# Latent attention on one core: the value products move from two quarters of TensorE to all four

## The chip, the cores and the metric

The program runs on one core of a Trainium2 chip. The metric is the device time of one execution in microseconds; the kernel before was timed three times, and the median counts. The engines are named PE (TensorE, with PEld for its weight loads), DVE (VectorE), ACT (ScalarE), POOL (GpSimd) and SP (SyncE, which here issues transfers).

## The reference, cut to what matters

A decoder of two layers on 128 sequences of 64 tokens with 128 features. Each layer is attention, cross-attention and a mixture of experts, with a residual and a layer norm behind each. Only the attention of the second layer is touched, with 16 heads and 64 latents a head:

```python
q = (x @ Wq + bq).reshape(B, T, 16, 8)
k = (x @ Wk + bk).reshape(B, T, 16, 64)
v = (x @ Wv + bv).reshape(B, T, 16, 64)
att = softmax(causal(einsum('bthl,bshl->bhts', q @ Wc, k) / sqrt(64)))
y = einsum('bhts,bshl->bthl', att, v).reshape(B, T, 16 * 64)
return y @ Wo + bo
```

The second einsum is what the change is about: for each of 128 sequences and 16 heads a product of a 64x64 matrix of weights with 64x64 values.

## The kernel before, in words

The six parts of the decoder run one after the other, each as a block of its own with its own buffers in SBUF and PSUM. The function `latent_attention` (from L1700) is the fourth.

It goes through 64 tiles of 128 tokens, and a tile holds two sequences, b = 0 on partitions 0 to 63 and b = 1 on partitions 64 to 127. Eight tiles make a group; the queries, keys and transposed inputs of the next group are prepared in "items" during the first six tiles of a group (none in the last group). Every engine has its own program, and the order of the work on each is written out by hand; semaphores tie them together. The middle 32 tiles run in a hardware loop, the first 16 and the last 16 are written out.

What PE does in the turn of tile t (`group`, L2253):

- `scores(t)` (L2183): puts the causal mask and the products of queries and keys into the two PSUM banks `score[t % 2]`. It waits until DVE has emptied these banks, which held the values of tile t - 2 (`scaled`, L2188).
- in odd turns an item, then `outputs(t - 3)` (L2243, 16 instructions), the first half of `transpose_o(t - 2)` (L2233) and of `project_v(t + 1)` (L2175).
- `transpose_max(t)` (L2201), a small transpose of the row maxima into the bank `extra`, which DVE reads in `spread_max` (L2062); its first half signals `mc_done`, its second `lower_done`.
- `values(t - 1)` (L2218): the value products, described below. Its last product signals `av_done`.
- `lower_scores(t)` (L2210), which subtracts the maxima in PSUM, after which ACT takes the exponential (L2004), the second half of `transpose_o(t - 2)` and of `project_v(t + 1)`, and in even turns an item.

Each value product has the weights of the softmax as its stationary operand, 64 rows by 64 columns, and the values with a column of ones as its moving operand, 64 rows by 65 columns. The operands lie on the 64 partitions of their sequence, so b chooses the upper or lower half of PE's rows; the partitions that the result is written to choose the left or right half of its columns. A product in f32 is two LDWEIGHTS and two MATMUL instructions, so the 32 products of a tile are 64 pairs. In the kernel before, sequence b writes to partitions 64b to 64b + 63, so only the quarters (rows 0 to 63, columns 0 to 63) and (rows 64 to 127, columns 64 to 127) are used, in turns. The heads are held in three places (`HEADS_OF`, L1696): heads 0 to 6 in the first score bank, 7 to 13 in the second, 14 and 15 in the bank `extra`. Those of `extra` come last, after a wait for `mc_done` (L2224), since DVE reads the maxima out of the same bank.

DVE then computes reciprocals of the ones column and multiplies (`scale`, L2073: three reciprocals and three products, those of `extra` first) into `o_sb`, whose rows are (sequence, query). PE transposes `o_sb` two heads at a time into `o_turned` (eight transposes a tile, four in each call), ACT copies the bank to `oT` (`copy_oT`, L1991), and `outputs` multiplies the eight chunks of `oT` with the eight chunks of Wo. DVE adds the residual and collects the moments; POOL normalises a whole group at once; SP places queries and keys, loads and stores.

Of the kernel before, what the change touches and what calls it, by code (L numbers as in the profile page):

```python
# [13 lines left out]
ACT = mybir.ActivationFunctionType  # L14
# [7 lines left out]
H, HD = 16, 8  # L22
P = 128
# [4 lines left out]
HALF = T // 2  # L28
# [17 lines left out]
def positive(v):  # L46

    return not isinstance(v, int) or v > 0
# [1645 lines left out]
LATENT = 64  # L1694
VCOLS = LATENT + 1
HEADS_OF = (range(0, 7), range(7, 14), range(14, 16))  # L1696
# [3 lines left out]
def latent_attention(nc, c, tag, x_in, x_out, w):  # L1700
# [7 lines left out]
    with ExitStack() as ctx:  # L1708
        def sb(name, shape, dt=F32):
            return ctx.enter_context(nc.sbuf_tensor(f"{tag}_{name}", shape, dt))  # L1710

        def ps(name, shape):
            return ctx.enter_context(nc.psum_tensor(f"{tag}_{name}", shape, F32))

        sem = ctx.enter_context(Semaphores(nc, tag))
# [15 lines left out]
        v_sb = sb("v", [P, 4, H, VCOLS])  # L1731
        prob = sb("prob", [P, 2, H, S])
        mt = sb("mt", [P, 32])
        mc = sb("mc", [64, 32], BF16)
        lower = sb("lower", [P, 2, 32, 32], BF16)
        recip = sb("recip", [P, H])
        o_sb = sb("o", [P, 2, H, LATENT])
        oT = sb("oT", [P, WO_CHUNKS, P])
        x_res = sb("x_res", [P, 2, T, P])
        y = sb("y", [P, 2, T, P])  # L1740
# [6 lines left out]
        o_turned = ps("o_turned", [P, 512])  # L1747
        extra = ps("extra", [P, 512])
        last_heads = extra[:, 0:2 * VCOLS].rearrange("p (h d) -> p h d", d=VCOLS)
# [3 lines left out]
        def values_of(t2, g):  # L1753

            if g == 2:
                return last_heads
            return score[t2][:, g, 0:7 * VCOLS].rearrange("p (h d) -> p h d", d=VCOLS)
# [10 lines left out]
        recip_done, scaled, res_done, stat_done, mv_done = map(sem, (  # L1768
            "recip_done", "scaled", "res_done", "stat_done", "mv_done"))
        res_biased, eps_done, rstd_done, ln_done = map(sem, ("res_biased", "eps_done", "rstd_done", "ln_done"))  # L1770

        passed = sem("passed")

        QPLACE, KPLACE = 12, 3
        PARTS = ((q_hi, q_lo, q_hi), (k_hi, k_hi, k_lo))
# [2 lines left out]
        with ExitStack() as part:  # L1778
# [3 lines left out]
            wq = tmp("wq", [P, P])  # L1782

            wk, wkT = y[:, 0, :, :], oT[:, :, :]
            wv = o_sb[:, 0, :, :].rearrange("p h d -> p (h d)")
            bv_w = x_sb[:, 1, :, :]
            wc2 = tmp("wc2", [HD, 2, LATENT])
            wcT = tmp("wcT", [P, 2, HD])
# [175 lines left out]
        def _(act):  # L1964
# [26 lines left out]
            def copy_oT(t, k):  # L1991
                act.wait_ge(ot_ps, 2 * t + k + 1)
                if k == 0 and positive(t):
                    act.wait_ge(y_done, t)
                nc.scalar.activation(oT[:, 4 * k:4 * k + 4, :].rearrange("p c q -> p (c q)"), o_turned[:, :], ACT.Copy)\  # L1995
                  .then_inc(ot_sb, 1)

            def exp(t, t2, slot, more_v):

                act.wait_ge(low_done, t + 1)  # L2000
                if positive(t - 1):
                    act.wait_ge(av_done, t - 1)
                s = score[t2][:, :, :].rearrange("p a (h q) -> p (a h) q", q=S)
                nc.scalar.activation(prob[:, t2, :, :], s, ACT.Exp).then_inc(prob_ok, 1)  # L2004
                if positive(t - 1):
                    copy_oT(t - 2, 1)
                if more_v:
                    copy_v(t + 1, slot, 1)
# [24 lines left out]
            for t in (TILES - 2, TILES - 1):  # L2033
                for k in range(2):
                    copy_oT(t, k)

        @block.vector
        def _(dve):
# [34 lines left out]
            def scale(t, t2):  # L2073

                dve.wait_ge(av_done, t + 1)
                if positive(t):
                    dve.wait_ge(scaled, 3 * t)
                if positive(t - 1):
                    dve.wait_ge(ot_ps, 2 * t - 2)
                for g in (2, 0, 1):  # L2080
                    nc.vector.reciprocal(recip[:, HEADS_OF[g].start:HEADS_OF[g].stop],
                                         values_of(t2, g)[:, :, LATENT]).then_inc(recip_done, 1)
                dve.wait_ge(recip_done, 3 * t + 3)
                for g in (2, 0, 1):
                    a, b = HEADS_OF[g].start, HEADS_OF[g].stop
                    nc.vector.tensor_tensor(o_sb[:, t2, a:b, :], values_of(t2, g)[:, :, 0:LATENT],  # L2086
                                            recip[:, a:b].unsqueeze(2).to_broadcast([P, b - a, LATENT]), ALU.mult)\
                      .then_inc(scaled, 1)

            def residual(t, r, n, i, u):  # L2090
# [65 lines left out]
        def _(pe):  # L2156
# [61 lines left out]
            def values(t, t2, slot, maxima):  # L2218
                pe.wait_ge(prob_ok, t + 1)
                pe.wait_ge(v_ok, 2 * t + 2)  # L2220
                pe.sem_inc(passed, 1)
                for first, second in ((0, 1), (1, 0), (2, 2)):
                    if first == 2:
                        pe.wait_ge(mc_done, maxima)  # L2224
                        pe.sem_inc(passed, 1)
                    for j in range(len(HEADS_OF[first])):
                        for b, g in enumerate((first, second)):
                            h, own = HEADS_OF[g].start + j, slice(64 * b, 64 * b + 64)
                            ins = nc.tensor.matmul(values_of(t2, g)[own, j, :], prob[own, t2, h, :], v_sb[own, slot, h, :],  # L2229
                                                   start=True, stop=True)  # L2230
                ins.then_inc(av_done, 1)

            def transpose_o(t, t2, k):  # L2233
                pe.wait_ge(scaled, 3 * t + 3)
                if positive(2 * t + k):
                    pe.wait_ge(ot_sb, 2 * t + k)
                for m in range(HALF):
                    h = 2 * (HALF * k + m)
                    ins = nc.tensor.transpose(o_turned[:, P * m:P * m + P],  # L2239
                                              o_sb[:, t2, h:h + 2, :].rearrange("p h d -> p (h d)"), c.ident[:, :])  # L2240
                ins.then_inc(ot_ps, 1)

            def outputs(t, last=False):  # L2243
# [517 lines left out]
def decoder_kernel(nc, a, out):  # L2761

    def weights(prefix):
        return {name[len(prefix):]: ap for name, ap in a.items() if name.startswith(prefix)}

    def tokens(name):
        return nc.dram_tensor(name, [B * S, D], F32, kind="Internal").ap()

    x0, ctx_in = (a[n].rearrange("b s d -> (b s) d") for n in ("x", "ctx_1024"))
    x1, x2, x3, x4, x5 = (tokens(f"after_{n}") for n in ("l0_attn", "l0_xattn", "l0_ffn", "l1_attn", "l1_xattn"))  # L2770
    with ExitStack() as ctx:
        c = Constants(nc, ctx)
        make_constants(nc, c)
        linear_attention(nc, c, "l0_attn", x0, x1, weights("L0_attn_"))
        cross_attention(nc, c, "l0_xattn", x1, ctx_in, x2, weights("L0_xattn_"), causal=True)
        moe_layer(nc, c, "l0_ffn", x2, x3, weights("L0_ffn_"))
        latent_attention(nc, c, "l1_attn", x3, x4, weights("L1_attn_"))
        cross_attention(nc, c, "l1_xattn", x4, ctx_in, x5, weights("L1_xattn_"), causal=False)
        top1_experts(nc, c, "l1_ffn", x5, out.rearrange("b s d -> (b s) d"), weights("L1_ffn_"))
# [19 lines left out]
```

## Time and profile before

| | us |
|---|---|
| three runs | 1845.44, 1847.72, 1851.83 |
| median | 1847.72 |
| the profiled execution | 1853.89 |
| its span, first to last instruction | 1852.2 |
| PE busy in the span | 1437.4 |
| DVE busy | 1106.2 |
| ACT busy | 686.8 |
| POOL busy | 529.9 |

An engine's busy time is a sum over its instructions, overlaps counted once. The profile's page gives it for the whole span, which has six parts with different limits; the views by stretch and the timeline give it for the latent attention alone, about 755 to 1330 us of the span. In a timeline row the first number is the start, the second the time from the first start to the last end of the instructions that were merged into it (xN says how many), and the bracket says how long the engine was idle before it and what ended that.

### The profile page before, as it was taken

The page shows a single profiled execution, that of the slowest core. Times are in us where ns is not written, and L with a number is a line of the kernel's source. Part 1 is how long each engine was busy: PE and PEld are TensorE (multiplying, and loading weights), DVE is VectorE, ACT ScalarE, POOL GpSimd, SP SyncE. Part 2 cuts the span into 40 slices and gives each one's busy share as a digit, 9 for nine tenths or more (in the row PEclk, how much of TensorE's full clock was granted, in tenths as well). Part 3 has the DMA queues.
Part 4 walks back from the last instruction along what each step waited for, and adds up shares of the span by engine and source line. Part 5 has one row for each costly group of instructions (what it writes and reads, how often), then busy time and mean ns, then how long its engine had stood idle before and what let it go on. Part 6 is the DMA issues. An engine that isn't in the chain of part 4 may idle for free. (4 is left out here: it accounts for less than half of the span.)

```text
span 1852.2 us, 43175 instructions
## 1 busy us (share of the span) xinstructions
PE 1437.4 (78%) x16469; PEld 999.7 (54%) x16469; DVE 1106.2 (60%) x2895; ACT 686.8 (37%) x1042; POOL 529.9 (29%) x571
## 2 busy tenths in 40 slices
PE   3898468888829373599999999999558777746997
PEld 1676335454428252377777667777435444424665
DVE  5888446776748542356556455555436677754675
ACT  1333146555512110344434344343236555522231
POOL 4577500422434202002022022021100243241565
PEclk9999789999965555799999999999869999976898
DMA  1122344555425301222122121120045455432221
GB/s 45 46 85 69 87 88 104 156 136 128 117 76 171 114 1 57 66 47 52 31 59 52 31 58 41 30 59 13 19 104 124 116 152 140 110 93 64 82 88 58
DMA packets 204946, 146.78 MB, mean 79 GB/s; under 512 B 18724, under 2 KB 177667, under 8 KB 204772
## 3 DMA queue, kind: packets, MB, share of 16 engines
q1 hardware_dynamic: 162660, 122.45, 26.4%
q10 hardware_dynamic: 41600, 20.97, 4.0%
q8 instruction: 131, 2.15, 0.5%
q0 software_dynamic: 512, 0.85, 0.2%
q14 instruction: 43, 0.35, 0.1%
HBM read 70.51 MB, written 26.74 MB: 53 GB/s over the span
## 5 line engine op out<-in xcount | busy, mean ns | idle before, releaser
L538 DVE TRANSPOSE_TENSOR_REDUCE l_xattn_mt<-l_xattn_score 128x32 f32<-128x1024 f32 x128 | 159.1, 1243 | 99.5 <-PE l_xattn_score L692 98.0
L479 ACT ACTIVATE l_xattn_prob<-l_xattn_score 128x1024 f32<-128x1024 f32 x128 | 131.0, 1024 | 182.2 <-PE l_xattn_score L707 182.2
L1995 ACT ACTIVATE l_attn_oT<-l_attn_o_turned 128x512 f32<-128x512 f32 x128 | 76.1, 594 | 167.6 <-PE l_attn_o_turned L2239 167.6
L2250 PE MATMUL l_attn_extra<-l_attn_wo,l_attn_oT 128*128 128x128 f32 x1024 | 130.6, 281 | 2.5 <-ACT l_attn_oT L1995 1.9
L1940 POOL TENSOR_SCALAR l_attn_var_eps<-l_attn_mv 128x8 f32<-128x8 f32 x8 | 2.0, 250 | 449.3 <-DVE l_attn_mv L2109 449.3
L2250 PEld LDWEIGHTS l_attn_extra<-l_attn_wo,l_attn_oT 128*128 128x128 f32 x1024 | 121.7, 193 | 13.6 <-issue 8.3
L2058 DVE TRANSPOSE_TENSOR_REDUCE l_attn_mt<-l_attn_score 128x32 f32<-128x1024 f32 x64 | 80.0, 1251 | 73.8 <-PE l_attn_score L2196 73.8
L2229 PE MATMUL l_attn_score<-l_attn_v,l_attn_prob 64*64 64x65 f32 x3584 | 118.4, 219 | 0.0
L2004 ACT ACTIVATE l_attn_prob<-l_attn_score 128x1024 f32<-128x1024 f32 x64 | 65.6, 1024 | 139.1 <-PE l_attn_score L2213 139.1
L2229 PEld LDWEIGHTS l_attn_score<-l_attn_v,l_attn_prob 64*64 64x64 f32 x3584 | 109.6, 134 | 6.0 <-issue 0.2
L692 PE MATMUL l_xattn_score<-q_st,k_st 128*64 128x256 f16 x1024 | 86.7, 295 | 30.4 <-DMA k_st<-l_xattn_k_lo 22.0
L707 PE MATMUL l_xattn_score<-l_xattn_lower,of_own 128*128 128x512 bf16 x256 | 83.5, 410 | 25.9 <-DVE l_xattn_lower L549 24.9
L415 POOL TENSOR_SCALAR l_xattn_var_eps<-l_xattn_mv 128x8 f32<-128x8 f32 x16 | 9.7, 609 | 318.0 <-DVE l_xattn_mv L584 318.0
L549 DVE TENSOR_TENSOR l_xattn_lower<-l_xattn_mc,neg_own 64x1024 bf16<-64x1024 bf16 x128 | 96.5, 754 | 4.4
L423 POOL TENSOR_SCALAR l_xattn_y<-l_xattn_y,l_xattn_mv,l_xattn_rstd 128x128 f32<-128x128 f32 x112 | 94.5, 855 | 2.6 <-POOL l_xattn_rstd L417 2.6
L722 PE MATMUL l_xattn_av_ps<-l_xattn_prob,l_xattn_v_st 128*32 128x64 f32 x4096 | 88.8, 225 | 2.6 <-ACT l_xattn_prob L479 2.2
L1988 ACT ACTIVATE l_attn_v<-l_attn_bank 128x512 f32<-128x512 f32 x128 | 76.8, 600 | 22.3 <-PE l_attn_bank L2181 19.1
L692 PEld LDWEIGHTS l_xattn_score<-q_st,k_st 128*64 128x64 f16 x1024 | 48.6, 114 | 66.7 <-issue 49.3
L408 POOL TENSOR_TENSOR l_xattn_x_res<-l_xattn_x_res,l_xattn_bo_all 128x1024 f32<-128x1024 f32 x16 | 38.0, 2374 | 160.1 <-DMA l_xattn_x_res<-after_l_attn 159.7
L2239 PE MATMUL l_attn_o_turned<-ident,l_attn_o 128*128 128x128 f32 x512 | 77.0, 273 | 0.8 <-ACT l_attn_oT L1995 0.8
L722 PEld LDWEIGHTS l_xattn_av_ps<-l_xattn_prob,l_xattn_v_st 128*32 128x32 f32 x4096 | 69.0, 112 | 10.5 <-ACT l_xattn_prob L479 6.0
L2086 DVE TENSOR_TENSOR l_attn_o<-l_attn_score,l_attn_recip 128x448 f32<-128x448 f32 x128 | 73.3, 614 | 0.0
(359 smaller groups left out, 3274.1 us busy)
## 6 DMA issues: line engine op xcount, KB each, us to landing
q_st<-l_xattn_q_hi SPq DMA_DIRECT2D x128, 64.0 KB
k_st<-l_xattn_k_hi SPq DMA_DIRECT2D x32, 256.0 KB, 4.9
l_xattn_num<-l_xattn_av SPq DMA_DIRECT2D x32, 256.0 KB, 5.0
l_xattn_x_res<-after_l_attn ACTq DMA_DIRECT2D x16, 512.0 KB, 4.0
l_xattn_rec<-l_xattn_recs SPq DMA_DIRECT2D x64, 128.0 KB
after_l_xattn<-l_xattn_y SPq DMA_DIRECT2D x16, 512.0 KB, 6.6
l_ffn_x<-after_l_xattn SPq DMA_DIRECT2D x32, 256.0 KB, 2.9
l_xattn_x<-after_l_attn ACTq DMA_DIRECT2D x12, 512.0 KB, 5.2
```

The source lines that it names most:

```text
L423: nc.gpsimd.tensor_scalar(y[:, t, :], y[:, t, :], mv[:, t, 0:1], rstd[:, t:t + 1], ALU.subtract, ALU.mult).then_inc(ln_done, 1)
L479: nc.scalar.activation(prob[:, t2, :], score[t2][:, :, :].rearrange("p a c -> p (a c)"), ACT.Exp)\
L538: nc.vector.tensor_reduce(mt[:, :], score[t2][:, :, :].rearrange("p a (c q) -> p (a c) q", q=32), AX.X, ALU.max, apply_transpose=True).the ...
L549: nc.vector.tensor_tensor(lower[0:64, t2, :, :], mc[:, :].unsqueeze(1).to_broadcast([64, 32, 32]), c.neg_own[0:64, :, :], ALU.mult).then_i ...
L692: ins = nc.tensor.matmul(s[64 * b:64 * b + 64, f // 2, 256 * (f % 2):256 * (f % 2) + 256], k_st[:, u, f, tok], q_st[:, u, f, :, tok], star ...
L707: ins = nc.tensor.matmul(score[t2][:, half, :], c.of_own[:, :], lower[:, t2, 16 * half:16 * half + 16, :].rearrange("p a q -> p (a q)"), s ...
L722: ins = nc.tensor.matmul(av_ps[32 * qd:32 * qd + 32, j, :], v_st[:, u, r, h, :], prob[:, r % 2, S * h:S * h + S], start=True, stop=True)
L1988: nc.scalar.activation(v_sb[:, slot, 8 * k:8 * k + 8, 0:LATENT], bank[k][:, :].rearrange("p (h d) -> p h d", d=LATENT), ACT.Copy).then_inc ...
L2058: nc.vector.tensor_reduce(mt[:, :], score[t2][:, :, :].rearrange("p a (c q) -> p (a c) q", q=32), AX.X, ALU.max, apply_transpose=True).the ...
L2229: ins = nc.tensor.matmul(values_of(t2, g)[own, j, :], prob[own, t2, h, :], v_sb[own, slot, h, :], start=True, stop=True)
L2239: ins = nc.tensor.transpose(o_turned[:, P * m:P * m + P], o_sb[:, t2, h:h + 2, :].rearrange("p h d -> p (h d)"), c.ident[:, :])
L2250: ins = nc.tensor.matmul(y_ps, oT[:, m, :], wo[:, m, :], start=(m == 0), stop=(m == WO_CHUNKS - 1))
```

## The change

The value products are spread over all four quarters. The result of a head goes to the partitions of its half of the heads: heads 0 to 7 to partitions 0 to 63, heads 8 to 15 to partitions 64 to 127. Sequence b goes to bank b of the score pair, for the first seven heads of each half (j = 0 to 6). For each j, four products follow each other: half 0 of b = 0 and b = 1, then half 1 of b = 0 and b = 1. The eighth head of each half (j = 7) goes to `extra`, at place b.

Both sequences would write the same partitions of `extra`, so these products are split: those of b = 0 come between j = 4 and j = 5, after the wait for `mc_done`, which stands before them, and signal a new semaphore `last_first`; those of b = 1 come at the very end, after a new wait for `last_first`. The number of products is the same.

`o_sb` is now held as (sequence, half, head in the half, latent) with rows (half, query), `recip` likewise. The reciprocals and products of DVE have the same sizes and the same number. A transpose now takes two heads of one sequence and both halves, and its 128 columns of output are written as two runs of 64, 256 columns apart. `copy_oT` writes two runs of 256 columns in place of one of 512.

```diff
-        recip = sb("recip", [P, H])
-        o_sb = sb("o", [P, 2, H, LATENT])
+        recip = sb("recip", [P, 2, H // 2])
+        o_sb = sb("o", [P, 2, 2, H // 2, LATENT])
...
-                nc.scalar.activation(oT[:, 4 * k:4 * k + 4, :].rearrange("p c q -> p (c q)"), o_turned[:, :], ACT.Copy)\
+                nc.scalar.activation(oT[:, :, :].rearrange("p (h c) q -> p h c q", h=2)[:, :, 2 * k:2 * k + 2, :], o_turned[:, :].rearrange("p (h c q) -> p h c q", h=2, c=2), ACT.Copy)\
...
-                for g in (2, 0, 1):
-                    nc.vector.reciprocal(recip[:, HEADS_OF[g].start:HEADS_OF[g].stop],
-                                         values_of(t2, g)[:, :, LATENT]).then_inc(recip_done, 1)
+                for g, r_of in ((2, recip[:, :, 7]), (0, recip[:, 0, 0:7]), (1, recip[:, 1, 0:7])):
+                    nc.vector.reciprocal(r_of, values_of(t2, g)[:, :, LATENT]).then_inc(recip_done, 1)
...
-                for first, second in ((0, 1), (1, 0), (2, 2)):
-                    if first == 2:
+                def head(out, j, half, b):
+                    own = slice(64 * b, 64 * b + 64)
+                    return nc.tensor.matmul(out[64 * half:64 * half + 64, :], prob[own, t2, 8 * half + j, :],
+                                            v_sb[own, slot, 8 * half + j, :], start=True, stop=True)
+
+                for j in range(7):
+                    if j == 5:
                         pe.wait_ge(mc_done, maxima)
                         pe.sem_inc(passed, 1)
-                    for j in range(len(HEADS_OF[first])):
-                        for b, g in enumerate((first, second)):
-                            h, own = HEADS_OF[g].start + j, slice(64 * b, 64 * b + 64)
-                            ins = nc.tensor.matmul(values_of(t2, g)[own, j, :], prob[own, t2, h, :], v_sb[own, slot, h, :],
-                                                   start=True, stop=True)
+                        for half in range(2):
+                            ins = head(last_heads[:, 0, :], 7, half, 0)
+                        ins.then_inc(last_first, 1)
+                    for half in range(2):
+                        for b in range(2):
+                            head(values_of(t2, b)[:, j, :], j, half, b)
+                pe.wait_ge(last_first, t + 1)
+                pe.sem_inc(passed, 1)
+                for half in range(2):
+                    ins = head(last_heads[:, 1, :], 7, half, 1)
                 ins.then_inc(av_done, 1)
...
-                    h = 2 * (HALF * k + m)
-                    ins = nc.tensor.transpose(o_turned[:, P * m:P * m + P],
-                                              o_sb[:, t2, h:h + 2, :].rearrange("p h d -> p (h d)"), c.ident[:, :])
+                    h, b = 2 * ((HALF * k + m) // 2), m % 2
+                    ins = nc.tensor.transpose(turned_to[:, :, m // 2, b, :],
+                                              o_sb[:, t2, b, h:h + 2, :].rearrange("p h d -> p (h d)"), c.ident[:, :])
```

## Rows read from the trace of the kernel before

**Rows 1.** The page: span, busy time of each engine, granted clock in 40 slices.
```profile
span 1852.2 us, 43175 instructions
PE 1437.4 (78%) x16469; PEld 999.7 (54%) x16469; DVE 1106.2 (60%) x2895; ACT 686.8 (37%) x1042; POOL 529.9 (29%) x571
PEclk9999789999965555799999999999869999976898
```
**Rows 2.** Windows of the stage: stretch, length, busy time and instructions of each engine, clock.
```profile
755.00:1330.00 575.00, 543.02 (x7174) 398.39 (x7174) 315.12 (x810) 230.50 (x361) 76.05 (x86) 0.98 0.19 41
790.00:1040.00 250.00, 240.74 (x3229) 177.06 (x3223) 141.54 (x364) 103.82 (x164) 34.72 (x38) 1.00 0.22 48
```
**Rows 3.** Timeline of PE in a turn without an item: start, length, instructions, idle before.
```profile
961.94 1.85 PE L2229 MATMUL l_attn_score<-l_attn_v,l_attn_prob 64*64 64x65 f32 x56
963.62 0.40 PE L2229 MATMUL l_attn_extra<-l_attn_v,l_attn_prob 64*64 64x65 f32 x8
963.96 0.60 PE L2213 MATMUL l_attn_score<-l_attn_lower,of_own 128*128 128x512 bf16 x2
964.40 0.60 PE L2239 MATMUL l_attn_o_turned<-ident,l_attn_o 128*128 128x128 f32 x4
...
965.27 0.38 PE L2181 MATMUL l_attn_bank<-l_attn_wv_s,l_attn_xT_lo 128*128 128x512 f16 x1
966.05 0.60 PE L2191 MATMUL l_attn_score<-causal,ident_b 128*128 128x512 bf16 x2 [0.40 <-DVE l_attn_o L2086]
...
967.14 2.05 PE L2250 MATMUL l_attn_extra<-l_attn_wo,l_attn_oT 128*128 128x128 f32 x16
```
**Rows 4.** Timeline of DVE in the same turn.
```profile
962.06 0.22 DVE L2067 TENSOR_REDUCE l_attn_mc<-l_attn_extra 64x32 bf16<-64x64 f32 x1 [1.04 <-PE l_attn_extra L2206]
962.31 0.68 DVE L2070 TENSOR_TENSOR l_attn_lower<-l_attn_mc,neg_own 64x1024 bf16<-64x1024 bf16 x1
964.26 0.17 DVE L2081 RECIPROCAL l_attn_recip<-l_attn_extra 128x2 f32<-128x2 f32 x1 [1.27 <-PE l_attn_extra L2229]
...
964.85 1.14 DVE L2086 TENSOR_TENSOR l_attn_o<-l_attn_score,l_attn_recip 128x448 f32<-128x448 f32 x2
```
**Rows 5.** Timeline of ACT in the same turn.
```profile
964.60 1.02 ACT L2004 ACTIVATE l_attn_prob<-l_attn_score 128x1024 f32<-128x1024 f32 x1 [2.19 <-PE l_attn_score L2213]
965.52 0.59 ACT L1995 ACTIVATE l_attn_oT<-l_attn_o_turned 128x512 f32<-128x512 f32 x1
```
**Rows 6.** Waits of 820 to 1035 us: who for whom, us in total, times, longest.
```profile
DVE l_attn_recip L2081 <- PE l_attn_extra L2229: 30.0, 25, 1.3
...
PEld l_attn_score L2191 <- DVE l_attn_o L2086: 12.9, 20, 0.9
...
PE l_attn_score L2191 <- DVE l_attn_o L2086: 5.0, 15, 0.4
```
**Rows 7.** Timeline of PE, then of DVE, around a turn that follows an item.
```profile
939.78 0.38 PE L2170 MATMUL l_attn_bank<-l_attn_xT_hi,l_attn_wk_s 128*128 128x512 f16 x1
940.00 0.59 PE L2191 MATMUL l_attn_score<-causal,ident_b 128*128 128x512 bf16 x2
...
944.94 1.85 PE L2229 MATMUL l_attn_score<-l_attn_v,l_attn_prob 64*64 64x65 f32 x56
...
945.06 0.22 DVE L2067 TENSOR_REDUCE l_attn_mc<-l_attn_extra 64x32 bf16<-64x64 f32 x1 [0.38 <-PE l_attn_extra L2206]
```
**Rows 8.** All value products of the kernel: duration min/median/max, first and last start.
```profile
L2229 PE MATMUL l_attn_score<-l_attn_v,l_attn_prob x3584: 216/218/268, 773.9 to 1319.1; 64*64 64x65 f32 x200
L2229 PE MATMUL l_attn_extra<-l_attn_v,l_attn_prob x512: 216/218/219, 775.6 to 1319.3; 64*64 64x65 f32 x171
```
**Rows 9.** Timeline of PE in the cross-attention: its value products.
```profile
1500.83 0.64 PE L722 MATMUL l_xattn_av_ps<-l_xattn_prob,l_xattn_v_st 128*32 128x64 f32 x32
...
1503.77 0.65 PE L722 MATMUL l_xattn_av_ps<-l_xattn_prob,l_xattn_v_st 128*32 128x64 f32 x32
```
**Rows 10.** The page: two copies of ACT, into one run and into runs of 64.
```profile
L1995 ACT ACTIVATE l_attn_oT<-l_attn_o_turned 128x512 f32<-128x512 f32 x128 | 76.1, 594 | 167.6 <-PE l_attn_o_turned L2239 167.6
...
L1988 ACT ACTIVATE l_attn_v<-l_attn_bank 128x512 f32<-128x512 f32 x128 | 76.8, 600 | 22.3 <-PE l_attn_bank L2181 19.1
```
**Rows 11.** Timeline of PE where the hardware loop turns back.
```profile
1038.96 0.60 PE L2191 MATMUL l_attn_score<-causal,ident_b 128*128 128x512 bf16 x2 [3.65 <-issue]
```

More of the change, by code:

```diff
@@ L1770, in latent_attention @@
         res_biased, eps_done, rstd_done, ln_done = map(sem, ("res_biased", "eps_done", "rstd_done", "ln_done"))
-        passed = sem("passed")
+        passed, last_first = sem("passed"), sem("last_first")
         QPLACE, KPLACE = 12, 3
@@ L1784, in latent_attention @@
             wk, wkT = y[:, 0, :, :], oT[:, :, :]
-            wv = o_sb[:, 0, :, :].rearrange("p h d -> p (h d)")
+            wv = o_sb[:, 0, :, :, :].rearrange("p b h d -> p (b h d)")
             bv_w = x_sb[:, 1, :, :]
@@ L2079, in scale @@
                     dve.wait_ge(ot_ps, 2 * t - 2)
-                for g in (2, 0, 1):
-                    nc.vector.reciprocal(recip[:, HEADS_OF[g].start:HEADS_OF[g].stop],
-                                         values_of(t2, g)[:, :, LATENT]).then_inc(recip_done, 1)
+                for g, r_of in ((2, recip[:, :, 7]), (0, recip[:, 0, 0:7]), (1, recip[:, 1, 0:7])):
+                    nc.vector.reciprocal(r_of, values_of(t2, g)[:, :, LATENT]).then_inc(recip_done, 1)
                 dve.wait_ge(recip_done, 3 * t + 3)
[L2084 to L2087, printed above, removed]
+                for g, o_of, r_of in ((2, o_sb[:, t2, :, 7, :], recip[:, :, 7]),
+                                      (0, o_sb[:, t2, 0, 0:7, :], recip[:, 0, 0:7]),
+                                      (1, o_sb[:, t2, 1, 0:7, :], recip[:, 1, 0:7])):
+                    nc.vector.tensor_tensor(o_of, values_of(t2, g)[:, :, 0:LATENT],
+                                            r_of.unsqueeze(2).to_broadcast([P, 2 if g == 2 else 7, LATENT]), ALU.mult)\
                       .then_inc(scaled, 1)
@@ L2221, in values @@
                 pe.sem_inc(passed, 1)
-                for first, second in ((0, 1), (1, 0), (2, 2)):
-                    if first == 2:
+                def head(out, j, half, b):
[4 more added lines that the diff above has]
+                    if j == 5:
                         pe.wait_ge(mc_done, maxima)
                         pe.sem_inc(passed, 1)
-                    for j in range(len(HEADS_OF[first])):
-                        for b, g in enumerate((first, second)):
-                            h, own = HEADS_OF[g].start + j, slice(64 * b, 64 * b + 64)
-                            ins = nc.tensor.matmul(values_of(t2, g)[own, j, :], prob[own, t2, h, :], v_sb[own, slot, h, :],
-                                                   start=True, stop=True)
+                        for half in range(2):
[8 more added lines that the diff above has]
+                    ins = head(last_heads[:, 1, :], 7, half, 1)
                 ins.then_inc(av_done, 1)
+            turned_to = o_turned[:, :].rearrange("p (h c b q) -> p h c b q", h=2, c=2, b=2)
             def transpose_o(t, t2, k):
```

## The prediction

> **What bounds the kernel now.** The page comes first: PE is the busiest engine, with 1437.4 of 1852.2 us [rows 1]. The change touches only one of six parts, so the windows come next: in the stretch of the latent attention PE is busy 543 of 575 us, and in its steady part 240.7 of 250, at a granted clock of 1.00, which is the level of 2.4 GHz; DVE has 141.5 and ACT 103.8 [rows 2]. This stage is bound by PE's program, and time taken from it counts if nothing else is late in its place.
>
> The third view is the timeline of one turn. I read it as a ring with two pieces. From the first value product (961.94) to the first instruction of the next scores (966.05) are 4.11 us; from there to the next values are the outputs, transposes and projections, which do not depend on when the values end. In the first piece PE works until about 965.65 and then stands idle for 0.40 us, ended by DVE's product L2086 [rows 3]. So the chain that closes the piece is not PE alone: last value product, ended about 964.02; DVE's first reciprocal at 964.26, 0.24 later; DVE's last product, ended 965.99 [rows 4]; next scores 0.06 later. In the waits DVE stands idle for the value products in each of the 25 turns of 820 to 1035 us, 1.2 us each, and PE then stands idle for DVE's result in 15 of them [rows 6]. Where an item fills PE behind the values, PE goes from it into the scores without a pause [rows 7]. In both kinds of turn the value products are on the path: either PE's own work follows them, or DVE's scaling follows them and PE follows that. What is taken from them is taken from the turn.
>
> **The part that pays: the spacing of the products.** The 56 and 8 instructions of L2229 start at 961.94 and the last ends at 964.02; one lasts 218 ns [rows 8], so the last starts 1.86 us after the first, 29.6 ns a step over 63 steps. One instruction is much longer than a step, so they overlap, and a quarter gets one every 59 ns, since two quarters take turns. With four quarters and the same 59 ns for each, a step is 14.8 ns. The nearest row for four at a time is the cross-attention's: 32 instructions of 64 columns, on four blocks of 32 columns, take 0.64 us from first start to last end, so (0.64 - 0.22) / 31 = 13.6 ns a step [rows 8, 9]. The bounds of the step are 13.6 ns (that row) and 29.6 ns (no gain at all); I take 14.8, next to the row with four at a time. 63 steps make 0.93 us.
>
> The trace shows products on different columns and the same rows at once (the cross-attention), and on different rows and different columns at once (L2229 before). It does not show different rows with the same columns, which the change needs for every pair b = 0 and b = 1. That is the largest unknown, and the third and fourth case below are its price.
>
> TensorE has to be handed 128 instructions in this time, against 64 in the cross-attention's row. The Trainium skill, TensorE: Matmul & The Clock Gate, section "Wait — 56ns, not 53.3ns?", says that matmuls never start closer together than about 25 ns however few columns they have. By that page the step would be 25 ns, the tile would save 0.29 us and the kernel 18 us, to about 1829. The row of the cross-attention shows 13.6 ns [rows 9], so here the measurement speaks against it.
>
> **The added wait.** The wait for `last_first` stands before the last two products (four instructions). Behind it in PE's queue are these, `lower_scores`, the transposes, `project_v` and the scores; DVE's reciprocals wait for the products, ACT's exponential for `lower_scores`. The signal comes from the 44th of 64 instructions; 16 follow it and cover 16 x 14.8 = 0.24 us. The signal itself needs the 0.218 us of the product plus a reaction, 0.06 us (DVE to PE) to 0.24 (PE to DVE, in the loop). So the pause lies between 0.218 + 0.06 - 0.24 = 0.04 and 0.218 + 0.24 - 0.24 = 0.22 us, and up to 0.1 more, since PE loads its next weights ahead and can't load past the wait; I take 0.20. The stretch from first to last start then is 0.93 + 0.20 = 1.13 us where it was 1.86: 0.73 us saved in each tile.
>
> **The moved wait.** `mc_done` now stands before the 41st instruction in place of the 57th, with 24 behind it where there were 8. DVE's reduction ends 0.34 us after the first product (962.28 against 961.94), in the turn with an item too (945.28 against 944.94) [rows 3, 4, 7]. The 40 instructions ahead take 0.59 us. Cover is left, 0.25 us; I cost it at nothing. If DVE's reduction came later than that, the difference would be paid in full.
>
> **What is late next.** `lower_scores` needs DVE's L2070, which ends 962.99, 1.05 us after the first product. After the change the products' last start is at 1.13 and `lower_scores` can follow at 1.13 + 0.16 (963.96 against the last start 963.80) = 1.29 us. It is not late, by 0.24 us; this also caps what could be saved at 2.02 - 1.1 = 0.9 us a tile. DVE's scaling keeps its 0.24 + 1.73 us behind the last product and moves with it, and so does PE's pause of 0.40. ACT's copy L1995 ends 966.11, 0.06 after the scores start, and its reader, `outputs`, starts at 967.14 [rows 3, 5]. That copy hangs on the exponential, which hangs on `lower_scores`, so it moves forward too. The exponential ends 965.62 and is needed by the next values, several us later.
>
> **Edits costed at nothing.** DVE's six instructions keep their sizes. ACT's copy in two runs: a copy into runs of 64 has 600 ns where the one into a single run has 594 [rows 10]; 0.006 us, beside PE's work. The eight transposes keep their reads and write two runs; PE's f32 instructions stream their columns in the same number. No row shows such an output; below nothing it can't be, and if each cost one more step of 14.8 ns it would be 0.12 us a tile, 8 us in all. SP and POOL have no new work. The gap of 3.65 us at the loop's turn [rows 11] stays.
>
> **The sum.** 64 tiles x 0.73 us = 47 us. It counts in the first and the last tile as well, as both have scaling and outputs behind them. From the profiled 1853.9 us that leaves 1807; the profile lay 6.2 us above the median of the runs, so the median comes to 1801. The other five parts don't change; their granted clock moves in and out of its upper level [rows 1], and a shift in time may move a few us either way.
>
> **The cases.**
> - *Four quarters run at once* (the sum above). Its own range: 0.9 us a tile saved, by the cap, gives 58 us and 1790. At the other end a step of 16.5 ns, a pause of 0.3 us and 8 us for the transposes give 1.34 us, so 0.52 a tile and 25 us: 1822. Chance 0.73.
> - *The supply of instructions gives out.* 64 instructions wait ready when the values begin, as in the cross-attention's row, and the second half leaves at the step seen now. 32 x 14.8 + 32 x 29.6 ns = 1.42 us, with no pause, as then the 16 instructions cover 0.47 us. It saves 0.44 a tile, 28 us: 1820. For it: no row shows 128 in a row faster than 29.6 ns. Against: the gain needs 2 x 14.8, and nothing in the windows shows PE waiting for its own issue at L2229. Chance 0.11.
> - *Rows that share columns take turns.* Then two quarters of the four run at once, as now; the step is 29.6 ns, the pause is covered, and the time is 1848. For it: the missing row. Chance 0.09.
> - *Slower: a turn between rows on the same columns costs a whole drain.* Place: each step from b = 0 to b = 1 on the same partitions. If no two instructions overlap, the step is the quarter's 59 ns: 63 x 0.059 = 3.7 us where there were 1.86, 1.86 x 64 = 119 us more, 1967. It decides from a step of 29.6 ns on; at 35 ns it would be 22 us. Against: two row halves already run at once on different columns. Chance 0.07.
>
> About 0.3% (5.5 us) is what a measurement of this kernel can tell from no change. The first two cases are faster by more, 0.84; the third is the same, 0.09; the fourth is slower, 0.07. The range of 1788 to 1838 holds the first two cases with their ends, and leaves out the third and fourth, 0.16.
>
> **What would show it.** In the timeline after, the value products of a turn should start within about 1.1 us of each other, in four groups: 40 instructions, 4, 16, 4, with a pause of about 0.2 us before the last. A length of 1.86 us would be the third case, an even stretch that slows in its second half the second. DVE's wait for the value products should fall from 1.27 to about 0.5 us, the idle 0.40 before the scores should stay, and the turn should come down from 8.5 to about 7.8 us. If the idle before `lower_scores` ended by L2070 shows up, the cap was reached. If the turn shortens less than the values do, a wait that I called covered was not.

## The result and the profile after

The changed kernel takes 1806.3 us (median of four runs, 1803.9 to 1808.8) where the kernel before takes 1849.8 in the same comparison: a ratio of 0.9767, 95% interval 0.9748 to 0.9786, 43 us faster. The forecast was 1801, in a range of 1788 to 1838.

The page of the kernel after, span and busy times, against [rows 1]:

```profile
span 1802.2 us, 43054 instructions
PE 1351.5 (75%) x16284; PEld 950.8 (53%) x16469; DVE 1106.6 (61%) x2895; ACT 686.9 (38%) x1042; POOL 530.7 (29%) x571
PEclk9999779999975555699999999999779999976998
```

The span is 50 us shorter, PE's busy time 86 us, and the other engines' busy times are the same within a microsecond. The 86 us are not all a gain: 16284 matmul records stand against 16469 weight loads, so 185 matmuls have no record, 63 of them at L2213 (65 records for 128 weight loads). A missing record shows as idle time that isn't there, as will be seen at L2213.

The windows of the stage after, a steady stretch, against [rows 2]:

```profile
790.00:1000.00 210.00, 200.70 (x2953) 145.48 (x2971) 131.91 (x338) 96.64 (x153) 34.64 (x38) 1.00 0.23 53
```

PE is busy 0.956 of the time, before 0.963, at the same upper level of the clock (2.4 GHz). The stage is still PE's.

The timeline of PE after, in a turn without an item, from the value products to those of the next turn, against [rows 3]:

```profile
932.39 0.81 PE L2224 MATMUL l_attn_score<-l_attn_v,l_attn_prob 64*64 64x65 f32 x40
...
933.04 0.27 PE L2224 MATMUL l_attn_score<-l_attn_v,l_attn_prob 64*64 64x65 f32 x1
933.08 0.23 PE L2224 MATMUL l_attn_extra<-l_attn_v,l_attn_prob 64*64 64x65 f32 x2
933.14 0.41 PE L2224 MATMUL l_attn_score<-l_attn_v,l_attn_prob 64*64 64x65 f32 x14
933.47 0.33 PE L2224 MATMUL l_attn_extra<-l_attn_v,l_attn_prob 64*64 64x65 f32 x4
933.96 0.38 PE L2213 MATMUL l_attn_score<-l_attn_lower,of_own 128*128 128x512 bf16 x1 [0.16 <-issue]
934.17 0.60 PE L2251 MATMUL l_attn_o_turned<-ident,l_attn_o 128*128 128x128 f32 x4
...
935.04 0.38 PE L2181 MATMUL l_attn_bank<-l_attn_wv_s,l_attn_xT_lo 128*128 128x512 f16 x1
935.81 0.61 PE L2191 MATMUL l_attn_score<-causal,ident_b 128*128 128x512 bf16 x2 [0.39 <-DVE l_attn_o L2086]
...
936.90 2.05 PE L2262 MATMUL l_attn_extra<-l_attn_wo,l_attn_oT 128*128 128x128 f32 x16
...
940.21 0.81 PE L2224 MATMUL l_attn_score<-l_attn_v,l_attn_prob 64*64 64x65 f32 x40
```

Read it in this order. The first 40 instructions take 0.81 us to the end of the last, which lasted 0.22: 0.59 us over 39 steps, 15 ns a step. The last four end at 933.80, so the last starts at 933.58: 1.19 us from first to last start, where it was 1.86 by the rows (1.87 by the unrounded starts). Between the 14 (the last of them starts at 933.14 + 0.41 - 0.22 = 933.33) and the last four (933.47) there is a pause of 0.14 us: the wait for `last_first`. The idle 0.16 before L2213 is no idle time but one of the missing records, as its xN of 1 instead of 2 tells. The idle time before the scores is 0.39 us, as before, and from values to values the turn has 7.82 us, where a turn of this kind had 8.50.

The timeline of DVE in the same turn, against [rows 4]:

```profile
932.51 0.22 DVE L2067 TENSOR_REDUCE l_attn_mc<-l_attn_extra 64x32 bf16<-64x64 f32 x1 [0.38 <-PE l_attn_extra L2206]
932.76 0.68 DVE L2070 TENSOR_TENSOR l_attn_lower<-l_attn_mc,neg_own 64x1024 bf16<-64x1024 bf16 x1
934.02 0.17 DVE L2081 RECIPROCAL l_attn_recip<-l_attn_extra 128x2 f32<-128x2 f32 x1 [0.58 <-PE l_attn_extra L2224]
...
934.61 1.14 DVE L2086 TENSOR_TENSOR l_attn_o<-l_attn_score,l_attn_recip 128x448 f32<-128x448 f32 x2
```

DVE does the same work in the same times; only its idle time before the first reciprocal has gone from 1.27 to 0.58 us. L2070 ends at 933.44, before `lower_scores` can start, so the cap of 0.9 us a turn was not reached.

### The profile page after: what moved, and what is told of

Same layout as the page of the kernel before. It is cut to its first block and busy times, and to the rows that moved or that the text cites. A ratio compares the mean times of both kernels' runs of the same rounds, so it can differ in the third digit from the quotient of the medians.

```text
span 1802.2 us, 43054 instructions
## 1 busy us (share of the span) xinstructions
PE 1351.5 (75%) x16284; PEld 950.8 (53%) x16469; DVE 1106.6 (61%) x2895; ACT 686.9 (38%) x1042; POOL 530.7 (29%) x571
## 5 line engine op out<-in xcount | busy, mean ns | idle before, releaser
L707 PE MATMUL l_xattn_score<-l_xattn_lower,of_own 128*128 128x512 bf16 x193 | 67.6, 407 | 39.6 <-DVE l_xattn_lower L549 34.7
L2224 PE MATMUL l_attn_score<-l_attn_v,l_attn_prob 64*64 64x65 f32 x3584 | 74.1, 223 | 0.0
L493 ACT ACTIVATE l_xattn_av<-l_xattn_av_ps 128x256 f32<-128x256 f32 x128 | 49.2, 385 | 64.6 <-PE l_xattn_av_ps L722 62.8
```

What stands on the lines that cost most here:

```text
L2224: return nc.tensor.matmul(out[64 * half:64 * half + 64, :], prob[own, t2, 8 * half + j, :], v_sb[own, slot, 8 * half + j, :], start=True, ...
```

## The experiments

Medians of whole runs scatter by several us here: the changed kernel was profiled twice (the second time as e10_changed_again), with spans of 1802.2 and 1808.3 us, and the 63 turns from the first `transpose_max` to the last take 501.2 and 501.1 us. All of the difference lies outside them. So the experiments are judged by the length of a turn first, which repeats within 0.01 us, and by the medians second. The table has the turn without an item, in the hardware loop and outside it, and the longest kind of turn, with an item; the stretch is first to last start of the 64 value-product instructions.

| kernel | stretch, us | turn in the loop | turn outside | turn with an item | median, us |
|---|---|---|---|---|---|
| before | 1.87 | 8.50 | 8.31 | 9.13 | 1849.8 |
| changed | 1.19 | 7.82 | 7.63 | 8.45 | 1806.3 |
| e4_shared_columns | 1.74 | 8.36 | 8.18 | 9.00 | 1844.3 |
| e1_diagonal_last | 1.06 | 7.69 | 7.50 | 8.33 | 1808.2 |
| e2_first_at_4 | 1.08 | 7.70 | 7.51 | 8.34 | 1798.7 |
| e3_first_at_6 | 1.31 | 7.93 | 7.75 | 8.57 | 1812.4 |
| e8_maxima_wait_early | 1.43 | 8.06 | 7.87 | 8.70 | 1822.0 |
| e5_bank_by_bank | 1.08 | 7.40 | 7.36 | 8.57 | 1795.5 |
| e6_av_wait_last | 1.08 | 7.58 | 7.61 | 8.34 | 1801.2 |
| e7_both | 1.08 | 7.36 | 7.36 | 8.57 to 8.66 | 1799.6 |
| e9_first_mask_early | 1.08 | 7.49 | 7.30 | 8.34 | 1792.9 |

**Do four quarters really work at once, and may two of them share columns?** e4_shared_columns runs the same products in another order (the first half of the last heads, with its wait for the maxima, stands between the two halves):

```diff
-                    for half in range(2):
-                        for b in range(2):
-                            head(values_of(t2, b)[:, j, :], j, half, b)
+                for half in range(2):
+                    ...
+                    for j in range(7):
+                        for b in range(2):
+                            head(values_of(t2, b)[:, j, :], j, half, b)
```

> The same products in another order: all of half 0 first, then all of half 1, so that only the two quarters with the same columns take turns. If rows that share columns run at once, a quarter has one instruction every 59 ns and two quarters give a step of 29.6 ns: the stretch is about 1.8 us and the kernel as slow as before the change, 1843 to 1850. If they took turns on their columns and the four-quarter order hid it, the step is 59 ns, the stretch 3.5 us and the kernel near 1955.

Its value products in the timeline, from the first of a turn to the last, and the first of the next turn:

```profile
926.90 0.97 PE L2224 MATMUL l_attn_score<-l_attn_v,l_attn_prob 64*64 64x65 f32 x25
...
928.64 0.22 PE L2224 MATMUL l_attn_extra<-l_attn_v,l_attn_prob 64*64 64x65 f32 x1
928.79 0.61 PE L2213 MATMUL l_attn_score<-l_attn_lower,of_own 128*128 128x512 bf16 x2
...
935.26 0.97 PE L2224 MATMUL l_attn_score<-l_attn_v,l_attn_prob 64*64 64x65 f32 x26
```

The first 25 have (0.97 - 0.27) / 24 = 29 ns a step, the step of the kernel before, though they now share their columns and not only run on different ones. The stretch is 1.74 us. Two quarters give one instruction every 29 ns on the diagonal and when they share columns, four give one every 15, and each quarter keeps its own pace of about 59. The third pair, two quarters on the same rows, was not run by itself. The median of 1844.3 lies in the expected 1843 to 1850, the stretch is a little under the expected 1.8 us; taking turns on the columns would have been twice as long.

**Where do the 0.26 us go that the stretch has above 63 steps of 14.7 ns?** Three kernels change only what stands around the new wait.

```diff
-                    if j == 5:
+                    if j == 4:        (e2_first_at_4)
+                    if j == 6:        (e3_first_at_6)
```

In e1_diagonal_last heads 7 and 15 are written as before the change, so this part of its output is not the reference's:

```diff
-                pe.wait_ge(last_first, t + 1)
-                ...
-                for half in range(2):
-                    ins = head(last_heads[:, 1, :], 7, half, 1)
+                pe.wait_ge(mc_done, maxima)
+                ...
+                for half in range(2):
+                    for b in range(2):
+                        own = slice(64 * b, 64 * b + 64)
+                        ins = nc.tensor.matmul(last_heads[own, half, :], prob[own, t2, 8 * half + 7, :],
+                                               v_sb[own, slot, 8 * half + 7, :], start=True, stop=True)
```

> The changed kernel without the split of the last heads: heads 7 and 15 are written by sequence, as before the change, four instructions on each diagonal quarter, so nothing waits for last_first and the maxima's wait moves back behind 56 instructions. The rows of these two heads land in the wrong order, so this part of the output is not the reference's; the work is the same. Theory A (the new wait and the refill behind it cost about 0.25 us a turn; the changed kernel has 1.19 us from first to last start of the value products, of which 63 x 14.7 ns = 0.93 is spacing): the stretch becomes 0.93 to 1.05 us (eight instructions on two quarters take 8 x 29.6 - 8 x 14.7 = 0.12 us longer), the kernel 9 to 16 us faster than the changed one, near 1793. Theory B (PE is supplied with instructions too slowly in the second half, whatever waits): the stretch stays at 1.15 or more and the kernel within 3 us of 1806.

> The first half of the last heads and its wait for the maxima stand before j = 4 instead of j = 5: 24 instructions instead of 16 cover the way of the signal last_first. Theory A (the way of the signal, 0.22 us of the product and about 0.1 us to PE, sets the pause): 24 x 14.7 = 0.35 us covers it, the stretch falls from 1.19 to about 1.05 us and the kernel by 7 to 9 us, to 1798. Theory B (supply): PE now waits for the maxima with 32 instructions given out in place of 40, so more is left to give out after it, and the stretch stays or grows by up to 0.1 us, 1806 to 1812.

> The first half of the last heads and its wait for the maxima stand before j = 6: only 8 instructions cover the way of last_first. Theory A: the pause grows by what 8 instructions no longer cover, 8 x 14.7 = 0.12 us, the stretch is 1.31 us and the kernel 7.5 us slower than the changed one, 1814. Theory B: no change or up to 0.1 us less, 1800 to 1806.

The timeline of e2_first_at_4, the end of the value products and the first of the next turn:

```profile
929.57 0.70 PE L2224 MATMUL l_attn_score<-l_attn_v,l_attn_prob 64*64 64x65 f32 x32
...
930.15 0.23 PE L2224 MATMUL l_attn_extra<-l_attn_v,l_attn_prob 64*64 64x65 f32 x2
930.20 0.53 PE L2224 MATMUL l_attn_score<-l_attn_v,l_attn_prob 64*64 64x65 f32 x22
930.53 0.33 PE L2224 MATMUL l_attn_extra<-l_attn_v,l_attn_prob 64*64 64x65 f32 x4
...
937.28 0.70 PE L2224 MATMUL l_attn_score<-l_attn_v,l_attn_prob 64*64 64x65 f32 x32
```

The same of e3_first_at_6:

```profile
932.28 0.93 PE L2224 MATMUL l_attn_score<-l_attn_v,l_attn_prob 64*64 64x65 f32 x48
...
933.10 0.23 PE L2224 MATMUL l_attn_extra<-l_attn_v,l_attn_prob 64*64 64x65 f32 x2
933.15 0.29 PE L2224 MATMUL l_attn_score<-l_attn_v,l_attn_prob 64*64 64x65 f32 x6
933.48 0.33 PE L2224 MATMUL l_attn_extra<-l_attn_v,l_attn_prob 64*64 64x65 f32 x4
...
940.22 0.93 PE L2224 MATMUL l_attn_score<-l_attn_v,l_attn_prob 64*64 64x65 f32 x48
```

And of e1_diagonal_last, where the last eight run on two quarters:

```profile
930.79 1.05 PE L2224 MATMUL l_attn_score<-l_attn_v,l_attn_prob 64*64 64x65 f32 x56
931.66 0.41 PE L2236 MATMUL l_attn_extra<-l_attn_v,l_attn_prob 64*64 64x65 f32 x8
932.00 0.61 PE L2213 MATMUL l_attn_score<-l_attn_lower,of_own 128*128 128x512 bf16 x2
```

The pair of `extra` (x2) holds the product that signals `last_first`. From its row to the row of the last four are 0.39 us in the changed kernel (933.08 to 933.47), 0.38 in e2 and 0.38 in e3: a fixed way, whatever lies between. What changes is the cover. In e3 the last of the covering products starts at 933.22 and the pause is 0.26 us, in the changed kernel 0.14, in e2 (last start 930.51, the four at 930.53) it is gone. The turns follow by the same amounts: 7.93, 7.82, 7.70. Theory A holds on all three, and theory B, a supply too slow for the second half, falls: in e2 more remains to be given out after the wait for the maxima, and it is the faster one; in e1 56 instructions start within 1.05 - 0.22 = 0.83 us, still 15 ns a step.

The medians follow for e2 and e3 (1798.7 and 1812.4 against 1806.3) but not for e1, which was expected near 1793 and has turns 0.13 us shorter than the changed kernel and a median 2 us above it. In its profiled execution the one turn where the loop goes back takes 13.6 us against 10.8, which takes back 2.8 of the 8 us: PE's granted clock fell to 0.50 there, and did not in the changed kernel. The parts outside the turns are 4.9 us longer. By its median alone e1 would be inconclusive.

A repeat of both kernels on one chip, and the kernel further below beside them:

> The changed kernel as it is, on the same chip as the next to it: 1804 to 1808.

> e2_first_at_4 as it is, on the same chip as the changed kernel. Its turns are 0.11 us shorter in the trace, which is 7 us over 63 turns: 6 to 8 us under the changed kernel, near 1799. If the parts outside the turns move it more than that, the difference is lost in their spread.

They took 1808.35 and 1799.41 us, 9 us apart, 0.9762 and 0.9725 of the kernel before. The turns were again 7.82 and 7.70, which is 7 us over all of them; the rest of the 9 lies within the scatter.

**Is the moved wait for the maxima really free?** e8_maxima_wait_early leaves all products of the changed kernel where they are and moves that wait forward.

```diff
-                    if j == 5:
+                    if j == 2:
                         pe.wait_ge(mc_done, maxima)
                         pe.sem_inc(passed, 1)
+                    if j == 5:
                         for half in range(2):
```

> The changed kernel with only the wait for the maxima moved, from before j = 5 to before j = 2, 16 instructions behind the first in place of 40. The prediction costed the moved wait at nothing since 40 instructions cover DVE's 0.34 us by 0.25 us. Theory A (cover by instructions): 16 x 14.7 = 0.24 us doesn't cover it, and with the way from the wait to the next product (0.18 us, as behind last_first) the pause is about 0.2 us a turn: 13 us slower than the changed kernel, 1819. Theory B (the wait is free wherever it stands, because PE runs ahead in its queue): 1806.

Its value products in a turn, and the first of the next:

```profile
936.90 1.06 PE L2224 MATMUL l_attn_score<-l_attn_v,l_attn_prob 64*64 64x65 f32 x40
...
937.86 0.44 PE L2224 MATMUL l_attn_score<-l_attn_v,l_attn_prob 64*64 64x65 f32 x14
938.22 0.33 PE L2224 MATMUL l_attn_extra<-l_attn_v,l_attn_prob 64*64 64x65 f32 x4
...
944.96 1.06 PE L2224 MATMUL l_attn_score<-l_attn_v,l_attn_prob 64*64 64x65 f32 x40
```

The same 40 from 937.37 us on, which begins with the first product behind the wait, and DVE's reduction:

```profile
937.38 0.33 PE L2224 MATMUL l_attn_score<-l_attn_v,l_attn_prob 64*64 64x65 f32 x6
...
937.02 0.22 DVE L2067 TENSOR_REDUCE l_attn_mc<-l_attn_extra 64x32 bf16<-64x64 f32 x1 [0.38 <-PE l_attn_extra L2206]
```

The 40 take 0.25 us more (1.06 for 0.81), the stretch is 1.43 us, the turn 8.06, and the median 1822 where 1819 was expected. Theory A holds: the wait costs what the instructions ahead of it don't cover, and at j = 5 these covered it. The sum's zero for this edit is confirmed, and so is its warning. But the first product behind the wait starts at 0.48 us of the turn's values (937.38 against 936.90), 0.14 behind the end of the reduction (937.24). So what had to be covered was 0.48 us and not 0.34, and of the 0.59 us ahead of j = 5 about 0.1 was left over, not 0.25.

**What closes a turn now?** The changed kernel still idles 0.39 us before the scores. Three edits on e2 take that apart.

```diff
-                if positive(t - 1):                                (e5_bank_by_bank)
-                    pe.wait_ge(scaled, 3 * (t - 1))
-                ...
                 for f in range(4):
+                    if f % 2 == 0:
+                        if positive(t - 1):
+                            pe.wait_ge(scaled, 3 * (t - 1) - 1 + f // 2)
+                        nc.tensor.matmul(s[:, f // 2, :], c.ident_b[:, :], ...)
...
-                dve.wait_ge(av_done, t + 1)                        (e6_av_wait_last)
                 if positive(t):
                     dve.wait_ge(scaled, 3 * t)
                 if positive(t - 1):
                     dve.wait_ge(ot_ps, 2 * t - 2)
+                dve.wait_ge(av_done, t + 1)
```

> On e2_first_at_4: the scores of a tile begin in the first bank as soon as DVE has scaled that bank, and wait for the last product only before the second bank. Theory A (what closes a turn without an item behind the values is DVE's scaling, with PE idle 0.40 us before the scores in the loop and about 0.2 us outside it): about 20 turns in the loop get 0.33 us shorter and 23 outside 0.2 us, together 11 us, near 1788; turns with an item behind the values stay as they are. Theory B (PE's own work closes the turn and the idle time shown is only the way from one engine to the other): no turn changes by more than 0.05 us, and the kernel stays within 3 us of e2.

> On e2_first_at_4: DVE waits for the value products after its two other waits of the scaling instead of before them. In the loop the first reciprocal comes 0.24 us behind the last product, outside it 0.05 us. Theory A: the two waits that stand behind the wait for the products make this 0.19 us; about 20 turns of the loop get 0.19 us shorter, 4 us in all, near 1795, and the turns outside the loop stay. Theory B: the loop itself makes the wait slower, wherever it stands: no change.

> Both edits of e5 and e6 on e2_first_at_4. If DVE's scaling is what closes the turns, PE's work is the next bound and the second edit adds little to the first (at most 0.07 us for 20 turns): 11 to 13 us under e2, near 1786. If they are independent, 15 us under it.

The scores of e5 in the timeline of PE:

```profile
942.24 0.39 PE L2192 MATMUL l_attn_score<-causal,ident_b 128*128 128x512 bf16 x1
942.56 0.41 PE L2196 MATMUL l_attn_score<-q_st,k_st 128*64 128x256 f16 x4
942.90 0.39 PE L2192 MATMUL l_attn_score<-causal,ident_b 128*128 128x512 bf16 x1
943.22 0.41 PE L2196 MATMUL l_attn_score<-q_st,k_st 128*64 128x256 f16 x4
943.56 2.05 PE L2262 MATMUL l_attn_extra<-l_attn_wo,l_attn_oT 128*128 128x128 f32 x16
```

The idle time is gone, and a turn in the loop has 7.40 us for 7.70, so DVE's scaling was what closed it. But the scores now take 1.32 us (942.24 to 943.56) where they took 1.09 (935.81 to 936.90 after the change), and the turns with an item, which never idled, went from 8.34 to 8.57 us. Neither theory had that price in it. In the trace the turns without an item win 9.7 us in all and those with one give 4.0 back. The median is 3 us under e2, not 11, and 3 us are within the scatter. e6 missed its expectation too: 0.12 us less in the loop and 0.10 more outside it, nothing in all. Why the turns outside got longer when the wait for the products came last is not settled by these runs. e7, expected near 1786, came to 1799.6: it adds nothing to e5 that can be measured (7.36 in the loop).

e9_first_mask_early keeps the order of the scores and lets only the first mask go early.

```diff
-                if positive(t - 1):
-                    pe.wait_ge(scaled, 3 * (t - 1))
                 s = score[r % 2]
                 for half in range(2):
+                    if positive(t - 1):
+                        pe.wait_ge(scaled, 3 * (t - 1) - 1 + half)
                     nc.tensor.matmul(
```

> On e2_first_at_4: only the mask of the first bank goes ahead as soon as DVE has scaled that bank; the mask of the second bank and all eight products wait for DVE's last product, in the order of before. e5 showed that PE takes 1.32 us for the scores when they change twice between full and half columns, 1.09 when they change once; this kernel keeps the 1.09. Theory A (that change of columns is what e5 paid 0.23 us for in each turn): turns with an item stay at 8.34 us, turns without one get about 0.2 us shorter, 7.50 in the loop and 7.36 outside; 43 turns make 7 us, near 1792. Theory B (what e5 paid for was the second wait itself): the turns with an item get 0.1 to 0.2 us longer here too, and nothing is won over e2.

Its scores in a turn without an item:

```profile
938.67 0.92 PE L2191 MATMUL l_attn_score<-causal,ident_b 128*128 128x512 bf16 x2
939.52 0.63 PE L2196 MATMUL l_attn_score<-q_st,k_st 128*64 128x256 f16 x8
940.07 2.05 PE L2262 MATMUL l_attn_extra<-l_attn_wo,l_attn_oT 128*128 128x128 f32 x16
```

The two masks now take 0.92 us, as the second waits until DVE has scaled its bank; the eight products and what follows keep their 0.55 (939.52 to 940.07, as 936.35 to 936.90 in the changed kernel), and no idle time stands before them. Turns without an item have 7.49 and 7.30 us, most turns with one keep their 8.34 (one in each group has 8.42 to 8.44). The median is 1792.9, ratio 0.9693 (0.9668 to 0.9717), beside 0.9762 (0.9738 to 0.9787) for the changed kernel on the same chip. It is a version that beats both kernels, with the whole computation kept. Over e2_first_at_4 on the same chip (1799.4) it wins 6.5 us of the 7 expected, and the turns are 0.21 us shorter (7.49 against 7.70 in the loop, 7.30 against 7.51 outside). Theory B falls, since a second wait alone costs the turns with an item next to nothing: what e5 paid for was going back and forth between masks and products. Whether their columns (128 and 64) are the reason is not shown, as they differ in type and length too (bf16, 512 and f16, 256).

## Why the prediction was right, and which terms were off

- *PE bounds the stage, and both kinds of turn hang on the value products.* Right: the stretch lost 0.67 us, the turns 0.68, with items (9.13 to 8.45) and without (8.50 to 7.82), in the loop and outside it. Nothing swallowed any of it.
- *The step of 14.8 ns, and the missing row.* Right in size: 15 ns over the first 40. e4_shared_columns settles what no row of before could: different rows with the same columns run at once. The third and fourth case had their whole chance on this. The Trainium skill's 25 ns between starts (TensorE: Matmul & The Clock Gate, section "Wait — 56ns, not 53.3ns?") does not bind here: 56 instructions in a row start 15 ns apart in e1.
- *The supply of instructions gives out.* It doesn't, by e1 and e2.
- *The stretch of 1.13 us.* This is the term that was mis-sized: 1.19 measured, by two errors that in part cancel. The steps at 0.93 us were to be followed by a pause of 0.20. The pause is only 0.12 us net of a step (0.14 from start to start), inside the bounds of 0.04 to 0.32, so this term was 0.08 too large. The other 0.14 of the 0.26 was in no term, since the sum let all 64 instructions fall evenly on four quarters. Of it 0.07 us are at the end, where the last four have two quarters to run on (0.11 us from the first to the last start, 933.47 to 933.58, against 0.04 at the full step). About 0.05 lie between the first 40 and the pause, where 20 instructions take 0.35 us (932.98 to 933.33) against 0.29: the first four of `extra` all fall on the two quarters of b = 0. The last 0.02 are in the first 40. The tile lost 0.06 us to the forecast, 64 tiles 4 us.
- *The moved wait costs nothing.* Right, by e8, which takes its cover away; the cover left over was sized at 0.25 us and is about 0.1, as the way from DVE's reduction to the product was not counted.
- *What is late next.* Right: DVE's chain kept its length, the idle time before the scores stayed at 0.39, L2070 was in time. The four groups of the last paragraph came as 40, 4, 16 and 4, but the first `extra` products and those of `score` are interleaved in time.
- *The edits costed at nothing.* Right: the four transposes of a call take 0.60 us before and after, and ACT's copy has 594 ns in both pages.
- *The sum.* It gave a profiled 1807 us and a median of 1801. With 0.67 us a tile in place of 0.73 the median comes to 1805; the kernel before itself has 1849.8 us in this comparison, 2.1 more than the three runs that the forecast started from. Together that is about 1807 against 1806.3. An agreement this close is luck: what lies outside the turns moves by 6 us between two executions of one kernel. What the trace bears out is the 0.68 us of a turn.

Of the 50 us by which the spans differ, 44.1 lie in the 63 turns: 545.3 before, 501.2 after. 62 ordinary turns at 0.68 make 42, and the turn where the loop goes back 2.5 (13.3 against 10.8). These 2.5 us are in no term of the forecast, and nothing ties them to the change. PE idles 2.7 to 4.2 us in that turn in every kernel. In three profiled executions (both of the changed kernel and e3) the granted clock stayed at 1.00 after it, which is 2.4 GHz, and the turn took 10.2 to 10.8 us. In the other ten, the kernel before among them, but also e1 and e2 with the products on four quarters, it fell to 0.50, which is 1.2 GHz, and the turn took 12.1 to 14.7. The other 6 us are outside the turns and no work of the change: the two profiled executions of the changed kernel differ by as much there.

## What to carry to other kernels

Small products whose operands fill a quarter of TensorE should be laid out so that consecutive ones fall on all four quarters, with the banks chosen by the half of the rows, as here; no run puts both halves of the rows into the same partitions of one bank, so whether the split of `extra` and its wait are needed stays untested. What the spread brings can be read beforehand from a row's step times the number of quarters it uses. A wait on one's own earlier result has a fixed way, here 0.38 us, so count the instructions between and move the signal forward until they cover it, but not so far that another wait, here that for the maxima, loses its own cover. And where an engine idles before a step, look whether a first instruction of that step can go alone before splitting the whole step: the split cost 0.23 us of PE's time in each turn, the single mask next to none.

## What the runs showed of the hardware

- A quarter takes one f32 instruction of 64 rows, 64 columns and 65 moving columns every 59 ns at the upper level of the clock, and this pace was the same in the three layouts that ran: 29 ns a step for two quarters on a diagonal [rows 3, 8], 29 ns for two that share their columns (e4), 15 ns for four.
- Instructions on different quarters start out of the program's order. In the changed kernel the rows of `extra` and of `score` alternate (933.03, 933.04, 933.08): the second instruction of an `extra` product waits for its quarter while the next head's first ones go ahead. The profile models the ends of matmuls, so nothing is shown of the order in which they end.
- From the row of the signalling pair to the first product behind a wait for it, PE needs 0.38 to 0.39 us (the changed kernel, e2, e3), of which the product itself is 0.22.
- Changing twice instead of once within the scores, from a mask (bf16, 128 columns) to products (f16, 64 columns), costs PE 0.23 us (e5, 1.32 against 1.09).
